# A tower of embedding, two attentions and experts: products over 192 channels split as 128 + 64 rows instead of 96 + 96, with the 64-row parts side by side

## The diff under test

Transposed activations now lie in two chunks of 128 rows: chunk 0 has channels 0 to 127, chunk 1 has channels 64 to 191. Weights are packed likewise. A product on side 0 takes 128 rows of chunk 1 (channels 64 to 191) and rows 0 to 63 of chunk 0; a product on side 1 takes 128 rows of chunk 0 and rows 64 to 127 of chunk 1 (channels 128 to 191). The 64-row matmuls of two products on opposite sides use different rows of the array and stand next to each other in the program, with outputs in different banks. `two_beside` has two such pairs with all four 64-row matmuls in the middle. Values and queries of the first attention are paired with each other; keys and the router's product stay alone. In b2 the five rotated parts come first, four of them in four different banks, and the values are made last, paired with the fifth part. The output projection lies in two banks instead of one. The first ranks move from bank 5 to bank 4.

```diff
--- before.py
+++ after.py
@@ -126,15 +126,15 @@
         eye, mask1, ramp = const("eye"), const("mask1"), const("ramp")
         rows_const = const("rows").rearrange("p (q a v) -> p q a v", q=2, v=2)
         wpatch = fview("wpatch").rearrange("p (k n) -> p k n", k=PK)
-        wqkv1 = fview("wqkv1", C).rearrange("p (c n) -> p c n", c=2)
-        wproj = fview("wproj", C).rearrange("p (c n) -> p c n", c=2)
-        wqk2 = fview("wqk2", C).rearrange("p (c s e n) -> p c s e n", c=2, s=5, e=2)
-        wv2 = fview("wv2", C).rearrange("p (c n) -> p c n", c=2)
+        wqkv1 = fview("wqkv1").rearrange("p (c n) -> p c n", c=2)
+        wproj = fview("wproj").rearrange("p (c n) -> p c n", c=2)
+        wqk2 = fview("wqk2").rearrange("p (c s e n) -> p c s e n", c=2, s=5, e=2)
+        wv2 = fview("wv2").rearrange("p (c n) -> p c n", c=2)
         wout = fview("wout").rearrange("p (k n) -> p k n", k=6)
-        wr = fview("wr", C).rearrange("p (c n) -> p c n", c=2)
+        wr = fview("wr").rearrange("p (c n) -> p c n", c=2)
         w2row = fview("w2row")
         bprow = fview("bprow")
-        small = fview("small", C)
+        small = fview("small")
         bcls = fview("bcls", 2)
 
 
@@ -157,6 +157,7 @@
         def of_group(g, s):
             w = Buffers()
             w.s, w.ps = s, ps[4 * s:4 * s + 4]
+            w.projected = banks[:, 4 * s + 2:4 * s + 4, 0:D]
             w.by_image = banks[:, 4 * s:4 * s + 4, 0:(R + 2) * GT * S].rearrange("p i (a q) -> p i a q", q=S)
             w.hB, w.zB, w.u = hand[g % 2]
             at[0] = (set0, set1)[s]
@@ -169,7 +170,7 @@
             if g == 2:
                 w.h = h2[:, :, :]
             w.o1 = w.z
-            w.fTa = carve(2 * GT * 128, C)
+            w.fTa = carve(2 * GT * 128)
             w.q1_all = carve(2 * GT * 128).rearrange("p (c n) -> p c n", c=2)
             w.q1 = w.q1_all[0:C]
             w.k1 = carve(2 * CT, C).rearrange("p (c i k) -> p c i k", c=2, k=S)
@@ -186,7 +187,7 @@
         def stage_b(g, s, probs, keyed, attended):
 
             w = of_group(g, s)
-            w.fTb = carve(2 * GT * 128, C)
+            w.fTb = carve(2 * GT * 128)
             w.qr_all = carve(2 * R * CT).rearrange("p (e i r q) -> p e i r q", e=2, i=GI, r=R)
             w.qr = w.qr_all[0:C]
             w.tmp = carve(2 * 4 * CT, C).rearrange("p (b m e i q) -> p b m e i q", b=2, m=2, e=2, q=S)
@@ -683,7 +684,7 @@
             def a2(g):
                 w = A[g]
                 act.wait_ge(zt_done, g + 1)
-                act.activation(w.fTa, w.ps[1][0:C, :], ACT.Copy).then_inc(zt_ready, 1)
+                act.activation(w.fTa, w.ps[1][:, :], ACT.Copy).then_inc(zt_ready, 1)
                 if g == 1:
                     copy_values(A[0], (2, 3))
 
@@ -698,7 +699,7 @@
                 act.wait_ge(k_done, g + 1)
                 for c in range(2):
                     act.activation(w.k1[:, c].rearrange("p i k -> p (i k)"), w.ps[2][0:C, CT * c:CT * c + CT],
-                                   ACT.Identity, bias=small[:, 2 + c:3 + c]).then_inc(k_ready, 1)
+                                   ACT.Identity, bias=small[0:C, 2 + c:3 + c]).then_inc(k_ready, 1)
                 if g == 0:
                     act.wait_ge(pads_a, 4)
                     act.wait_ge(v_done, 1)
@@ -706,7 +707,7 @@
                 act.wait_ge(q_done, g + 1)
                 for c in range(2):
                     act.activation(w.q1[:, c, :], w.ps[3][0:C, 256 * c:256 * c + 256], ACT.Identity,
-                                   bias=small[:, c:c + 1]).then_inc(q_ready, 1)
+                                   bias=small[0:C, c:c + 1]).then_inc(q_ready, 1)
                 if g:
                     act.wait_ge(v_done, g + 1)
                     copy_values(w, (0, 1))
@@ -729,14 +730,14 @@
                 w = A[g]
                 act.wait_ge(ot_done, g + 1)
                 for c in range(2):
-                    act.activation(w.fTa[:, 256 * c:256 * c + 256], w.ps[2][0:C, 256 * c:256 * c + 256], ACT.Identity,
+                    act.activation(w.fTa[:, 256 * c:256 * c + 256], w.ps[2][:, 256 * c:256 * c + 256], ACT.Identity,
                                    bias=small[:, 4 + c:5 + c]).then_inc(ot_ready, 1)
 
             def b1(g):
                 w = B[g]
                 act.wait_ge(ut_done, g + 1)
                 for c in range(2):
-                    act.activation(w.fTb[:, 256 * c:256 * c + 256], w.ps[0][0:C, 256 * c:256 * c + 256], ACT.Identity,
+                    act.activation(w.fTb[:, 256 * c:256 * c + 256], w.ps[0][:, 256 * c:256 * c + 256], ACT.Identity,
                                    scale=small[:, 6 + c:7 + c]).then_inc(ut_ready, 1)
                 if g in (0, 3):
 
@@ -745,7 +746,7 @@
             def b2(g):
                 w = B[g]
                 act.wait_ge(v2_done, g + 1)
-                act.activation(w.v2.rearrange("p t n -> p (t n)"), w.ps[1][:, 0:GT * D], ACT.Copy).then_inc(v2_ready, 1)
+                act.activation(w.v2.rearrange("p t n -> p (t n)"), w.ps[3][:, 0:GT * D], ACT.Copy).then_inc(v2_ready, 1)
 
             def b3(g):
                 w = B[g]
@@ -776,7 +777,7 @@
             def b7(g):
                 w = B[g]
                 act.wait_ge(mt_done, g + 1)
-                act.activation(w.fTb, w.ps[1][0:C, :], ACT.Copy).then_inc(mt_ready, 1)
+                act.activation(w.fTb, w.ps[1][:, :], ACT.Copy).then_inc(mt_ready, 1)
 
             def gate_exp(q):
 
@@ -785,7 +786,7 @@
 
             def copy_ranks():
                 act.wait_ge(ranks_done, 1)
-                act.activation(ranks[:, :], ps[5][:, RANKS:RANKS + RT * E], ACT.Copy).then_inc(ranks_read, 1)
+                act.activation(ranks[:, :], ps[4][:, RANKS:RANKS + RT * E], ACT.Copy).then_inc(ranks_read, 1)
 
             def copy_table(n):
                 act.wait_ge(table_done, n + 1)
@@ -992,7 +993,7 @@
                     dve.wait_ge(hsum_ready, g - 1)
                 dve.wait_ge(hb_ready, g + 1)
                 dve.wait_ge(proj_done, g + 1)
-                dve.tensor_tensor(w.hB, w.ps[3][:, 0:GT * D].rearrange("p (t n) -> p t n", t=GT), w.h,
+                dve.tensor_tensor(w.hB, w.projected, w.h,
                                   ALU.add).then_inc(h1_ready, 1)
                 layer_stats(g, 1, w.hB, h1_ready)
                 if g >= 2:
@@ -1009,7 +1010,7 @@
                     if n >= 2:
 
                         dve.wait_ge(rope_add, g * 5 + (n - 1))
-                    eo = w.ps[(2, 3, 0)[n % 3]][0:C, 0:2 * CT].rearrange("p (e i q) -> p e i q", e=2, i=GI)
+                    eo = w.ps[(2, 3, 0, 1, 2)[n]][0:C, 0:2 * CT].rearrange("p (e i q) -> p e i q", e=2, i=GI)
                     turn = const("turn", C).rearrange("p (m e q) -> p m e q", m=2, e=2)
                     for m in range(2):
                         last = dve.tensor_tensor(w.tmp[:, n % 2, m], eo,
@@ -1273,13 +1274,48 @@
                     if ready:
                         pe.wait_ge(*ready(t))
                     for c in range(2):
-                        last = pe.transpose(bank[0:C, 256 * c + 128 * t:256 * c + 128 * t + 128],
-                                            src[:, t, C * c:C * c + C], eye)
+                        last = pe.transpose(bank[:, 256 * c + 128 * t:256 * c + 128 * t + 128],
+                                            src[:, t, 64 * c:64 * c + 128], eye)
                 return last
 
-            def real(fT, c):
-
-                return fT[:, 256 * c:256 * c + 256].rearrange("p (i q) -> p i q", q=32)[:, :, 0:S]
+            def real(fT, rows, c):
+
+                return fT[rows, 256 * c:256 * c + 256].rearrange("p (i q) -> p i q", q=32)[:, :, 0:S]
+
+            def of_tile(fT, rows, c, t):
+
+                return fT[rows, 256 * c + 128 * t:256 * c + 128 * t + 128]
+
+            def main(out, side, operands, **flags):
+
+                return mm(out, *operands(slice(0, 128), 1 - side), **flags)
+
+            def rest(out, side, operands, **flags):
+
+                return mm(out, *operands(slice(64 * side, 64 * side + 64), side), tile_position=(64 * side, 0), **flags)
+
+            def alone(out, operands):
+                main(out, 1, operands, start=True, stop=False)
+                return rest(out, 1, operands, start=False, stop=True)
+
+            def beside(pair):
+
+                for side, (out, operands) in enumerate(pair):
+                    main(out, side, operands, start=True, stop=False)
+                for side, (out, operands) in enumerate(pair):
+                    last = rest(out, side, operands, start=False, stop=True)
+                return last
+
+            def two_beside(first, second):
+
+                for side, (out, operands) in enumerate(first):
+                    main(out, side, operands, start=True, stop=False)
+                for side, (out, operands) in enumerate(first):
+                    rest(out, side, operands, start=False, stop=True)
+                for side, (out, operands) in enumerate(second):
```

(137 more changed lines are left out.)

## The computation

```python
# tokens: 32 images x (1 class token + 25 patches) = 832 rows of 192 channels, fp32
h = concat(cls_tok, conv16x16(x) + b + pos)
# attention 1: 12 heads of 16, causal within an image
qkv = layernorm(h) @ W_attn + b_attn          # 192 -> 576
h = h + causal_attention(q, k, v) @ W_proj + b_proj
# block 2 on u = layernorm(h)
x = rms_norm(u, norm1_w)
q, k, v = split(x @ w_qkv, [768, 192, 192])   # 12 query heads, 3 key/value heads of 64
q, k = rope(q), rope(k)                       # rotated even and odd channels
x2 = u + causal_attention(q, repeat(k, 4), repeat(v, 4)) @ w_out
m = rms_norm(x2, norm2_w)
logits = m @ w_router                         # 192 -> 16 experts, top 2
y = x2 + sum over top 2 of gate * (silu(m @ Wg[e]) * (m @ Wu[e])) @ Wd[e]
out = h + y
```

## The kernel as it stood

| what | before |
|---|---|
| median of 3 runs | 280.23 us (279.46 to 281.28) |
| the profiled execution's own time | 281.31 us |
| its span | 279.5 us |
| TensorE matmul busy | 245.4 us, 88% of the span |
| TensorE weight load busy | 219.5 us, 79% |
| VectorE busy | 141.0 us, 50% |
| ScalarE busy | 91.9 us, 33% |
| GpSimd busy | 98.6 us, 35% |
| L1015, VectorE's multiplication in b2, two to a part | 0.58 us each |
| mean granted TensorE clock | 0.976 of full |

### Profiler output for the unedited kernel

How to read it: one execution, slowest core, us unless ns; L and a number is a source line. 1 busy time by engine, 2 the same in 40 slices (tenths; PEclk the granted TensorE clock), 3 DMA queues, 4 the chain that set the end, 5 groups by cost and what they waited for, 6 DMA issues and landing times.

```text
span 279.5 us, 5713 instructions
## 1 busy us (share of the span) xinstructions
PE 245.4 (88%) x2283; PEld 219.5 (79%) x2283; DVE 141.0 (50%) x376; ACT 91.9 (33%) x253; POOL 98.6 (35%) x102
## 2 busy tenths in 40 slices
PE   8988988899798999698999979987999999999910
PEld 8886877788697878687999979877899899996610
DVE  0166935767834766644746775364464333331205
ACT  0928742314523016412612212203333233333400
POOL 4035001296021395021347022217567455522220
PEclk9999999999999999999999979999999999999975
DMA  7603895005001005001000000354999211210036
GB/s 273 276 2 113 331 416 219 0 0 227 2 0 25 0 15 212 2 0 26 0 0 4 0 2 2 76 155 117 370 370 356 88 47 54 59 42 27 18 106 205
DMA packets 11169, 29.63 MB, mean 106 GB/s; under 512 B 1700, under 2 KB 5908, under 8 KB 10884
## 3 DMA queue, kind: packets, MB, share of 16 engines
q1 hardware_dynamic: 8116, 23.74, 23.3%
q0 software_dynamic: 1872, 3.84, 4.7%
q10 hardware_dynamic: 1152, 1.64, 1.7%
HBM read 25.33 MB, written 3.88 MB: 105 GB/s over the span
## 4 chain that ended last, share of the span: by engine, by line
PE 51%; DVE 16%; POOL 14%; issue 11%; ACT 4%; DMA 3%; POOLq 0%; DVEq 0%; ACTq 0%
PE banks L1486 6%; PE banks L1419 5%; PE banks L1615 5%; PE banks L1297 4%; POOL experts L573 4%; POOL parts L634 4%; PE banks L1436 3%; PE banks L1639 3%; PE banks L1609 3%; PE banks L1506 3%; POOL rstd_a L528 2%; DVE experts L908 2%; POOL front L628 2%; PE banks L1345 2%; POOL experts L578 2%
## 5 line engine op out<-in xcount | busy, mean ns | idle before, releaser
L634 POOL DMA_INDIRECT parts<-front,entry_rows x19 | 20.2, 1064 | 31.4 <-DVE front L1235 31.1
L1419 PE MATMUL banks<-experts,front 96*96 96x208 f32 x160 | 29.3, 339 | 1.3 <-DVE experts L1015 1.3
L1419 PEld LDWEIGHTS banks<-experts,front 96*96 96x96 f32 x160 | 25.9, 163 | 4.0 <-DVE experts L1015 2.0
L573 POOL TENSOR_TENSOR experts<-experts 96x416 f32<-96x416 f32 x20 | 23.6, 1187 | 13.3 <-DVE experts L1015 13.3
L1015 DVE TENSOR_TENSOR experts<-banks,constants 96x416 f32<-96x416 f32 x40 | 21.4, 581 | 11.3 <-PE banks L1419 5.9
L528 POOL TENSOR_TENSOR rstd_a<-variance_a,constants 128x2 f32<-128x2 f32 (+1 forms) x8 | 6.9, 860 | 55.5 <-DVE variance_a L901 36.3
L1615 PE MATMUL banks<-probs_by_key,experts 128*128 128x128 f32 x192 | 25.7, 284 | 0.0
L1615 PEld LDWEIGHTS banks<-probs_by_key,experts 128*128 128x128 f32 x192 | 22.6, 191 | 1.9
L628 POOL DMA_INDIRECT front<-moe_in,entry_rows x20 | 19.5, 975 | 12.4 <-issue 5.2
L1287 PE MATMUL banks<-constants 128*128 128x96 f32 x188 | 23.4, 276 | 0.0
L1639 PE MATMUL banks<-experts,probs_by_key 128*128 128x192 f32 (+1 forms) x114 | 22.0, 329 | 0.7 <-ACT probs_by_key L857 0.7
(11 more groups left out here) (208 smaller groups left out, 452.2 us busy)
## 6 DMA issues: line engine op xcount, KB each, us to landing
experts<-wgu SPq DMA_DIRECT2D x6, 768.0 KB, 5.6
experts<-wgu SPq DMA_DIRECT2D x8, 576.0 KB, 9.9
patches<-xp SPq DMA_DIRECT2D x6, 384.0 KB, 5.3
experts<-wdn SPq DMA_DIRECT2D x1, 2304.0 KB, 13.1
experts<-wdn SPq DMA_DIRECT2D x8, 288.0 KB, 6.7
front<-fw SPq DMA_DIRECT2D x1, 1840.0 KB, 6.9
front<-fw SPq DMA_DIRECT2D x1, 776.0 KB, 9.0
attended<-xp SPq DMA_DIRECT2D x2, 384.0 KB, 7.5
```

The costliest lines, as they stand in the source:

```text
L573: pool.tensor_tensor(to, w.tmp[:, n % 2, :, 0], w.tmp[:, n % 2, :, 1], ALU.add).then_inc(rope_add, 1)
L634: pool.indirect_dma_start(parts, bass.IndirectOffsetOnAxis(ent_rows[:, 1, j:j + 1], 0), xy[:, j * D:j * D + D], None).then_inc(y_out, 16)
L1419: last = mm(w.ps[(2, 3, 0)[n % 3]][0:C, CT * e:CT * e + CT], wqk2[:, k, (n + 4) % 5, e, :], real(w.fTb, k), start=(k == 0), stop=(k == 1))
```

## Forecast, written ahead of the run

TensorE was taken to bound most of the attention half, busy for 88% of the span. The terms -3.5 - 0.9 + 1.1 - 0.6 sum to -3.9 us, so 276.3 us, range 273.8 to 279.2.

## Measured

Run time went up by 2.3%.

| | before | after |
|---|---|---|
| median | 280.75 us | 287.24 us |
| ratio after to before, 95% interval | | 1.0233 [1.018, 1.0286] |
| span of the profiled execution | 279.5 us | 285.2 us |
| mean granted TensorE clock in it | 0.976 | 0.962 |
| matmul / weight load busy | 245.4 / 219.5 us | 247.6 / 207.9 us |

The kernel became 2.3% slower, 6.5 us, where 3.9 us less were forecast. The medians are of four runs each; one run of the kernel after was a slow execution (293.72 us at a granted clock of 0.939), and the ratio is taken without it. TensorE's matmul busy time rose by 2.2 us although the paired products stream a quarter fewer columns, when two 64-row matmuls beside each other are counted once.

A forecast was written before the change was run, and what follows sets the result against it.

The forecast's parts named there:

- The step on the late values: First attention, group 0: values paired with queries take about 2.4 us after the keys instead of 1.31, delay 1.1 us.
- the forecast had them 0.6 us shorter: First attention, group 1: its pair of values and queries returns 0.6 us.
- a pair of products costs 3.17 units instead of 4: Paired 192-channel products: two 128-row and two 64-row matmuls replace four 96-row ones, 21% less.
- The forecast's price: Expert stage: 192 64-row matmuls took 15.0 us, 78 ns each, beside 134 ns for a 128-row one.
- where 3.5 were forecast: Second attention, last two groups: chain stays on TensorE, 16.7 us together; 21% of it saves 3.5 us.
- the three output projections on the chain: Output projections, shaped like the values' product (1.30 us): three on the chain give 0.3 us each, together 0.9.
- Groups 0 and 1 of the second attention give nothing: Rotated products there gain nothing: GpSimd's additions and spreading set the pace until 64.93 us; TensorE idles some 2.5 us.

The follow-up runs named there:

- with the parts grouped: Against the changed kernel, the first four rotated parts ordered as four 128-row, eight 64-row and four 128-row matmuls; 287.1 us, one run.

## Afterwards

### Why the prediction was wrong

It forecast 3.9 us less, and 6.5 us more came (280.75 to 287.24 us).

**The main cause is TensorE's granted clock, which fell to about half (windows of 0.50 and 0.53) after two idle stretches, one that the change lengthened (1.33 to 2.63 us, ahead of group 1's keys) and one that it opened (2.30 us, ahead of group 0's last rotated part).** With filler matmuls put into these two stretches and nothing else altered, the kernel took 281.94 us, a ratio of 1.0078 to the kernel before where the change had 1.0233: 4.3 of the 6.5 us. The forecast's sum has no term for the clock, it gave slower by over 1% only 0.06, and it looked for the idle time in the rotated products of groups 0 and 1 alone. Two thirds of the price (3.1 of 4.6 us in the trace) lie in the first attention. Behind the first gap the windows stood at 0.50 from 28 to 34 us and at 1.00 again from 36 to 38; behind the second at 0.53 from 62 to 64 and at 1.00 again from 66 to 68.

**The step on the late values was right in kind and too small, and its consequence was left out.** It put the delay of group 1's keys at 1.1 us, from pairing values with queries while ScalarE spreads the values before anything else. From keys to values took 2.9 us before (18.49 to about 21.4) and 4.7 after (18.91 to 23.6), and group 1's keys followed group 0's after 8.1 us instead of 6.4. Of the 1.8 us more to the values, the keys, which stay unpaired, are 0.5 (1.62 to 2.12 us), and the rest is the pair. TensorE then idled 2.63 us instead of 1.33, and at half clock group 1's products took 8.2 instead of 4.7 us; the forecast had them 0.6 us shorter. That this wait could bring the clock down was not considered. When ScalarE copied queries and transposes ahead of the spreading, with TensorE's program as changed, the kernel took 281.82 us (ratio 1.0067): the late values with the clock's fall behind them made up about 4.7 us by the ratios (3.7 us by the spans of the profiled executions). This and the filler's 4.3 us overlap and are not to be added.

**The step "a pair of products costs 3.17 units instead of 4" failed on its size.** In the rotated products eight matmuls took 2.46 us (1.58 + 0.88) instead of 2.81 (7.03 us by 20, times 8): 12% less and not 21%. The 64-row matmuls do run side by side at 0.088 us a record, half of a 128-row one; but each change between 128 and 64 rows costs 0.18 us there, and there are two such changes in every eight matmuls. The forecast's price was read off the expert stage, where six matmuls of one kind follow each other (twelve 64-row records in 0.87 us, 203.76 to 204.63 us of the kernel before) and the weight loads stood idle only once in a step, 0.23 us ahead of them. In the first four rotated parts of groups 2 and 3 the first weight load behind each change stood idle for 0.28 us. So groups 2 and 3 gave 2.1 us (17.8 to 15.7) where 3.5 were forecast, and the three output projections on the chain 0.3 us together (1.58, 1.44 and 1.44 us to 1.39, 1.40 and 1.40) where 0.9 were.

**What stays unpaired was taken as unchanged.** It got slower: keys from 1.62 to 2.12 us and the router's product from 1.06 to 1.37, with a change of rows ahead of each matmul. All four router products lie on the chain, 0.3 us each, which the sum had at nothing. With values and queries unpaired too, the kernel took 289.77 us, and these products 6.6 us in a group instead of 5.1: pairing as such helps, and the loss is not its price.

**"Groups 0 and 1 of the second attention give nothing" failed: they lost 2.0 and 0.6 us.** The forecast saw TensorE idle there, but stopped at GpSimd as the pace. With the values last, TensorE's last pair waits for VectorE, ScalarE copies the values only then, ahead of the next group's transposes, and the chain runs through both and the next group's keys. In group 0, half clock adds 1.5 us: from the first scores to group 0's second scores it took 35.4 us before and 37.4 after, and 35.9 with the fillers. The new order by itself so cost about 0.5 us. With the values first again, that stretch took 35.6 us; but the products unpaired for it cost 3.4 us in groups 2 and 3, the clock fell ahead of the output product, and the kernel took 289.19 us.

**What came back unforeseen:** before, the clock fell once between 150 and 170 us (0.91 in that stretch, twelve records of the output product in 3.87 us); after, it stayed at 1.00 there (2.19 us), which gives 1.7 us in the two profiled executions:

```profile
163.63 3.87 PE banks L1486 x12
```

```profile
169.94 2.19 PE banks L1529 x12
```

The first line is of the kernel before, the second of the one after. So the loss is 8.4 us at 133 us of the kernel before, falls by 2.1 us in groups 2 and 3 and by 1.7 us here, and grows by 1.1 us behind, 0.6 of it two router products, to the 5.7 us at the end of the span. With the values first and unpaired, in the kernel of 289.19 us, the fall at the output product was back (3.87 us). In all three kernels TensorE had waited 1.35 us shortly before that product. Why the clock fell in two of them and not in the third stays open.

### What to carry to other kernels

A gain in the array's work can be lost twice: in the wait it opens for a slower engine, and in the clock that TensorE has when it comes back (windows of 0.50 and 0.53 here, behind waits of 2.63 and 2.30 us). After such a change, look at the granted clock in short windows behind each new wait, and try matmuls that compute nothing in the wait. The kernel already had such filler matmuls in its older waits (188 records, 23.4 us before); the change lengthened one wait and opened another, and neither had any. Before pairing a product that another engine waits for with one that nobody waits for, look whose copy stands next in that engine's order. Split 128 + 64 rows only where many matmuls of one kind can stand together; alone, the two key products of a group took 2.12 us in that form where 96 + 96 rows took 1.62.

### What the runs showed of the hardware

With 208 columns, a change between 128-row and 64-row matmuls cost 0.18 us at a granted clock of 1.00: eight 64-row records behind one took 0.88 us and sixteen, with the parts grouped, 1.58, so eight more took 0.70. In the timeline of the changed kernel the weight loads behind the changes in group 0's keys stood idle for 0.28 us each, and two records took 0.52 us from start to start instead of about 0.35 (with the parts grouped, eight 128-row records without a change took 1.41 us). Each of these loads began 0.07 us before the records ahead of it ended (19.40 against 18.91 + 0.56); from 20.96 on, with no change between the values' and the queries' 128-row records, the next load began 0.32 us before that end (21.23 against 20.96 + 0.59):

```profile
18.91 0.56 PE L1291 MATMUL banks<-experts,front 128*96 128x208 f32 x2 [0.78 <-ACT experts L687]
...
19.40 0.24 PEld L1295 LDWEIGHTS banks<-experts,front 64*96 64x96 f32 x2 [0.28 <-issue]
19.40 0.59 PE L1295 MATMUL banks<-experts,front 64*96 64x208 f32 x2
19.92 0.24 PEld L1291 LDWEIGHTS banks<-experts,front 128*96 128x96 f32 x2 [0.28 <-issue]
...
20.96 0.59 PE L1291 MATMUL banks<-front,experts 128*128 128x192 f32 x2
...
21.23 0.33 PEld L1291 LDWEIGHTS banks<-experts,front 128*96 128x96 f32 x2
```

In these runs the length of a gap did not settle whether the clock fell. Ahead of the last rotated part TensorE waited about 2.3 us in group 0 and 2.1 in group 1 of the changed kernel; the clock fell behind the first and not the second (1.00 from 102 to 112 us). With the parts grouped, group 0's gap was even longer (2.6 us) and the clock was 1.00 from 60 to 68 us. With values and queries unpaired, gaps of 2.3 and 2.1 us had windows of 0.50 behind them in both groups. And the wait of 1.35 us ahead of the output product was followed by 0.50 in the kernel before (164 to 166 us) and by 1.00 in the changed one (170 to 190). What the runs do show is that with work put into the two long gaps the clock stayed at 1.00 (18 to 36 and 55 to 68 us).
